# Projection and mixer of the last sequence with plain float32 products

### Which function is being tuned?

```python
h = tok(x)                                    # table rows times weights
h = h + attn(layernorm(h))                    # 16 heads of 16, causal, rope
h = h + ffn(layernorm(h))
# attn ends in:  y @ wp.T + bp
# ffn:
x_prev = shift(x, 1)                          # zeros before the first token
xr = mu_r * x + (1 - mu_r) * x_prev
xk = mu_k * x + (1 - mu_k) * x_prev
r = sigmoid(xr @ W_r.T)
k_act = square(relu(xk @ W_k.T))
out = r * (k_act @ W_v.T)
```

### What was edited?

For the last sequence the products `p`, `r`, `k` and `o` are single float32 products with the unsplit operands. The high and low parts of that sequence's `y`, `r`, `k` and squared activation are no longer made, and their steps are gone from the lists of ScalarE and VectorE (`rh0.3 rh1.3 kh0.3 kh1.3 ah0.3 ah1.3`, and `Z0.3 Z1.3 rl0.3 rl1.3 kl0.3 kl1.3 al0.3 al1.3`); TensorE's and GpSimd's lists are as before. The four unsplit weights are loaded a second time by SyncE into buffers no longer in use: `loadlate.3` stands after `ml.12`, ahead of `sh1.3`, and `loadlast.3` between `mh.14` and `ml.14`. `W_v` is not halved in this copy; the halving moves to the last addition.

```diff
 ORDER, "sp":
-... yo.10 mh.12 ml.12 sh1.3 sl1.3 mh.13 ml.13 yo.11 rb.8 ... rb.11 mh.14 ml.14 mh.15 ml.15 out1.1 ...
+... yo.10 mh.12 ml.12 loadlate.3 sh1.3 sl1.3 mh.13 ml.13 yo.11 rb.8 ... rb.11 mh.14 loadlast.3 ml.14 mh.15 ml.15 out1.1 ...
 ORDER, "act", end:
-U3.15 U4.15 U5.15 z0.2 y.15 z1.2 Z1.3 rh0.2 rh1.2 n20.3 z0.3 kh0.2 r0.2 z1.3 rh0.3 kh1.2 k0.2 r1.2 rh1.3 kh0.3 ah0.2 k1.2 r0.3 sq1.2 kh1.3 ah1.2 k0.3 ah0.3 sq0.3 k1.3 r1.3 ah1.3 sq1.3
+U3.15 U4.15 U5.15 z0.2 y.15 z1.2 Z1.3 rh0.2 rh1.2 n20.3 z0.3 kh0.2 r0.2 z1.3 kh1.2 k0.2 r1.2 ah0.2 k1.2 r0.3 sq1.2 ah1.2 k0.3 sq0.3 k1.3 r1.3 sq1.3
 ORDER, "dve", end:
-n20.2 Z0.3 Y.14 mix0.2 n21.2 Y.15 mm0.2 Z1.3 mm1.2 p0.3 s20.3 p1.3 s21.3 n21.3 mix0.3 mm0.3 rl0.3 mm1.3 rl1.3 kl0.3 sq0.2 al0.2 kl1.3 al1.2 al0.3 o0.2 o1.2 al1.3 o0.3 f0.3 o1.3 f1.3
+n20.2 Y.14 mix0.2 n21.2 Y.15 mm0.2 mm1.2 p0.3 s20.3 p1.3 s21.3 n21.3 mix0.3 mm0.3 mm1.3 sq0.2 al0.2 al1.2 o0.2 o1.2 o0.3 f0.3 o1.3 f1.3
@@ -231,6 +229,9 @@
         mix_hi, mix_lo = ((sb(f"mix_{x}", [P, KC, T], F32R), qk[:, 0]) for x, qk in (("hi", qk_hi), ("lo", qk_lo)))
         y_hi, y_lo = (mix_hi[0], x_hi), (mix_lo[0], x_lo)
         gate = (sb("gate", [P, TB, C]), emb[:].rearrange("p t c -> p (t c)")[:, 0:TB * C].rearrange("p (t c) -> p t c", t=TB))
+        wp_late = wtok[:].rearrange("p k c -> p (k c)")[:, 0:KC * C].rearrange("p (k c) -> p k c", k=KC)
+        wr_late, wk_late = (rope[:, j, :].rearrange("p (k c) -> p k c", k=KC) for j in range(2))
+        wv_late = vx[0][:].rearrange("p t h d -> p (t h d)")[:, 0:KC * C].rearrange("p (k c) -> p k c", k=KC)
         ytok = h
         neg = h1[0][0:2].rearrange("p t c -> p (t c)")[:, 0:T]
         ln = [dict(stats=sb(f"ln_stats{j}", [P, TB, 6]), mv=sb(f"ln_mv{j}", [P, TB, 2]),
@@ -276,6 +277,7 @@
         sq_done, fin_done = ([[sem(f"{s}{x}{u}") for u in range(2)] for x in "fl"] for s in ("sq_done", "fin_done"))
         zero_set = sem("zero_set")
         stored = sem("stored")
+        late_in, last_in = sem("late_in"), sem("last_in")
 
         stage = probs[0].rearrange("p a b c -> p (a b c)")[:, 0:KC * 3 * C].rearrange("p (k c) -> p k c", k=KC)
         flat = probs[1].rearrange("p a b c -> p (a b c)")
@@ -337,6 +339,17 @@
                     sp.dma_start(to, of.rearrange("(k p) c -> p k c", p=P)).then_inc(rest_in, 16)
                 for to, of in ((bvcol[:], b_v), (bprow, b_p), (muc[:], mu)):
                     sp.dma_start(to, of).then_inc(rest_in, 16)
+            elif item == "loadlate":
+
+                sp.wait_ge(filled, max(place(name, b) for name in ("h0", "h1")))
+                for name in ("R0", "I0", "R1", "I1"):
+                    sp.wait_ge(*read_out(name, b))
+                for to, of in ((wp_late, w_p), (wr_late, w_r), (wk_late, w_k)):
+                    sp.dma_start(to, of.rearrange("(k p) c -> p k c", p=P)).then_inc(late_in, 16)
+            elif item == "loadlast":
+
+                sp.wait_ge(pv_done, TB * NG * b)
+                sp.dma_start(wv_late, w_v.rearrange("(k p) c -> p k c", p=P)).then_inc(last_in, 16)
             elif item == "neg":
 
                 sp.wait_ge(neg_set, 1)
@@ -552,23 +565,33 @@
             elif item[0] in "pro":
                 u = int(item[1])
                 n = own(b)
-                a_hi, a_lo, w_hi, w_lo = {"p": (y_hi[n], y_lo[n], wp_hi, wp_lo), "r": (mix_hi[n], mix_lo[n], wr_hi, wr_lo),
-                                          "o": (mix_hi[n], mix_lo[n], wv_hi, wv_lo)}[item[0]]
-                slot_free(pe, item, key)
-                if item[0] == "p":
-                    if b == 0:
-                        pe.wait_ge(rest_split, 2)
-                    if n:
+                slot_free(pe, item, key)
+                if n:
+                    w, x = {"p": (wp_late, y), "r": (wr_late, mix_r[n]), "o": (wv_late, mix_k[n])}[item[0]]
+                    products = [(w, x, k) for k in range(KC)]
+                    if item == "p0":
+                        pe.wait_ge(late_in, 48)
+                    if item[0] == "p":
                         pe.wait_ge(*read_out("Z0", b))
                         pe.wait_ge(*read_out("Z1", b))
+                    elif item[0] == "r":
+                        pe.wait_ge(*read_out(f"z{u}", b))
                     else:
+                        pe.wait_ge(sq_done[n][u], 1)
+                        pe.wait_ge(last_in, 16)
+                else:
+                    a_hi, a_lo, w_hi, w_lo = {"p": (y_hi[n], y_lo[n], wp_hi, wp_lo), "r": (mix_hi[n], mix_lo[n], wr_hi, wr_lo),
+                                              "o": (mix_hi[n], mix_lo[n], wv_hi, wv_lo)}[item[0]]
+                    products = [(w, x, k) for w, x in ((w_hi, a_hi), (w_lo, a_hi), (w_hi, a_lo)) for k in range(KC)]
+                    if item[0] == "p":
+                        if b == 0:
+                            pe.wait_ge(rest_split, 2)
                         for c in range(KC):
                             pe.wait_ge(y_lo_done[c], b + 1)
-                elif item[0] == "r":
-                    pe.wait_ge(lo_done[n]["r"][u], turn(b) + 1)
-                else:
-                    pe.wait_ge(lo_done[n]["a"][u], turn(b) + 1)
-                products = [(w, x, k) for w, x in ((w_hi, a_hi), (w_lo, a_hi), (w_hi, a_lo)) for k in range(KC)]
+                    elif item[0] == "r":
+                        pe.wait_ge(lo_done[n]["r"][u], turn(b) + 1)
+                    else:
+                        pe.wait_ge(lo_done[n]["a"][u], turn(b) + 1)
                 for j in range(2):
                     tb = 2 * u + j
                     for m, (w, x, k) in enumerate(products):
@@ -579,8 +602,12 @@
                 u = int(item[1])
                 slot_free(pe, item, key)
                 n = own(b)
-                pe.wait_ge(lo_done[n]["k"][u], turn(b) + 1)
-                products = [(w, x, k) for w, x in ((wk_hi, mix_hi[n]), (wk_lo, mix_hi[n]), (wk_hi, mix_lo[n])) for k in range(KC)]
+                if n:
+                    pe.wait_ge(*read_out(f"z{u}", b))
+                    products = [(wk_late, mix_k[n], k) for k in range(KC)]
+                else:
+                    pe.wait_ge(lo_done[n]["k"][u], turn(b) + 1)
+                    products = [(w, x, k) for w, x in ((wk_hi, mix_hi[n]), (wk_lo, mix_hi[n]), (wk_hi, mix_lo[n])) for k in range(KC)]
                 for c in range(KC):
                     for m, (w, x, k) in enumerate(products):
                         mm = pe.matmul(bank(item, key)[:, TH * c:TH * c + TH], w[:, k, P * c:P * c + P], x[:, k, TH * u:TH * u + TH],
@@ -705,7 +732,8 @@
             elif item in ("Z0", "Z1"):
                 c = int(item[1])
                 act.wait_ge(filled, place(item, b))
-                act.activation(y_hi[1][:, c, :], bank(item, key), ACT.Copy).then_inc(hi_done[1]["y"], 1)
+                act.wait_ge(y_lo_done[c], b)
+                act.activation(y[:, c, :], bank(item, key), ACT.Copy).then_inc(emptied[SLOT[item, key]], 1)
             elif item in ("yh0", "yh1"):
                 c = int(item[2])
                 act.wait_ge(y_norm, KC * b + c + 1)
@@ -730,7 +758,10 @@
                 u = int(item[1])
                 act.wait_ge(filled, place(item, b))
                 n = own(b)
-                act.wait_ge(lo_done[n]["r"][u], turn(b) + 1)
+                if n:
+                    act.wait_ge(filled, place(f"r{u}", b))
+                else:
+                    act.wait_ge(lo_done[n]["r"][u], turn(b) + 1)
                 act.activation(mix_r[n][:, :, TH * u:TH * u + TH], bank(item, key).rearrange("p (c t) -> p c t", c=KC),
                                ACT.Relu).then_inc(emptied[SLOT[item, key]], 1)
             elif item in ("z0", "z1"):
@@ -751,7 +782,8 @@
             elif item in ("sq0", "sq1"):
                 u, n = int(item[2]), own(b)
                 act.wait_ge(*read_out(f"k{u}", b))
-                act.wait_ge(lo_done[n]["k"][u], turn(b) + 1)
+                if not n:
+                    act.wait_ge(lo_done[n]["k"][u], turn(b) + 1)
                 act.activation(mix_k[n][:, :, TH * u:TH * u + TH], mix_r[n][:, :, TH * u:TH * u + TH], ACT.Square).then_inc(sq_done[n][u], 1)
             elif item[0] == "n":
                 normalise(act, item, key)
@@ -801,7 +833,8 @@
                 u = int(item[2])
                 engine.wait_ge(*read_out(f"k{u}", b))
                 n = own(b)
-                engine.wait_ge(lo_done[n]["k"][u], turn(b) + 1)
+                if not n:
+                    engine.wait_ge(lo_done[n]["k"][u], turn(b) + 1)
                 half = mix_r[n][:, :, TH * u:TH * u + TH]
                 engine.tensor_tensor(mix_k[n][:, :, TH * u:TH * u + TH], half, half, ALU.mult).then_inc(sq_done[n][u], 1)
             elif item in ("yn0", "yn1"):
@@ -819,7 +852,11 @@
                 engine.wait_ge(*read_out(f"o{u}", b))
                 n = own(b)
                 half = gate[n][:, 2 * u:2 * u + 2, :]
```

(11 more changed lines are left out.)

### What does the profiler show before the change?

How to read it: one execution, slowest core, us unless ns; L and a number is a source line. 1 busy time by engine, 2 the same in 40 slices (tenths; PEclk the granted TensorE clock), 3 DMA queues, 4 the chain that set the end, 5 groups by cost and what they waited for, 6 DMA issues and landing times.

```text
span 289.8 us, 6099 instructions; the slowest of 8 cores (281.4 to 289.8 us)
## 1 busy us (share of the span) xinstructions
PE 263.2 (91%) x2085; PEld 172.0 (59%) x2085; DVE 216.5 (75%) x546; ACT 167.3 (58%) x262; POOL 169.8 (59%) x211
## 2 busy tenths in 40 slices
PE   8689669899999998999999999999999998978992
PEld 3257446675645454646666657566447666447892
DVE  6315332599988979978989876988994996586955
ACT  1034313441379837497667877627897767743870
POOL 4237703886365865653868557776884676746521
PEclk9799988999999999999999999999999999999998
DMA  5989976212501733511710351263153112000004
GB/s 115 137 68 222 87 58 159 61 42 84 147 3 37 208 76 113 161 45 40 201 28 20 98 158 42 60 184 114 35 148 93 46 43 75 3 1 2 0 3 144
DMA packets 19668, 24.35 MB, mean 84 GB/s; under 512 B 6853, under 2 KB 11030, under 8 KB 19638
## 3 DMA queue, kind: packets, MB, share of 16 engines
q1 hardware_dynamic: 17910, 19.64, 25.1%
q0 software_dynamic: 768, 2.75, 9.6%
q10 hardware_dynamic: 960, 1.57, 2.1%
HBM read 7.17 MB, written 2.20 MB: 32 GB/s over the span
## 4 chain that ended last, share of the span: by engine, by line
PE 49%; DMA 17%; DVE 14%; POOL 6%; issue 5%; ACT 4%; SPq 3%; ACTq 0%; POOLq 0%; DVEq 0%
DMA emb<-in_table,row_id 8%; PE ps_pv L465 7%; DMA inv_dram<-inv_sums 5%; PE ps_L L575 4%; PE ps_C L498 3%; DMA inv_rows<-inv_dram 3%; PE ps_L L520 3%; PE ps_A L498 3%; DVE ps_C L859 3%; PE ps_pv L594 3%; DVE ps_B L859 2%; PE ps_B L451 2%; PE ps_A L451 2%; DVE ps_A L859 2%; ACT probs L653 2%
## 5 line engine op out<-in xcount | busy, mean ns | idle before, releaser
L1010 POOL TENSOR_SCALAR_AFFINE_SELECT probs<-probs 128x512 f32<-128x512 f32 x64 | 41.3, 654 | 41.6 <-ACT probs L653 34.6
L465 PE MATMUL ps_pv<-probs,vx 128*17 128x128 f32 (+3 forms) x512 | 43.2, 437 | 0.5 <-POOL probs L1010 0.4
L653 ACT ACTIVATE probs<-ps_A 128x1024 f32<-128x1024 f32 (+2 forms) x34 | 30.1, 884 | 8.1 <-PE ps_A L451 7.9
L859 DVE CUSTOM_DVE_ANT_0 ps_C<-ps_C,cst 128x512 f32<-128x512 f32 (+1 forms) x52 | 31.5, 645 | 4.0 <-PE ps_C L434 3.9
L653 ACT ACTIVATE probs<-ps_B 128x1024 f32<-128x1024 f32 (+2 forms) x33 | 29.3, 887 | 7.3 <-PE ps_B L451 6.5
L653 ACT ACTIVATE probs<-ps_C 128x1024 f32<-128x1024 f32 (+2 forms) x29 | 25.3, 871 | 10.6 <-PE ps_C L451 7.2
L859 DVE CUSTOM_DVE_ANT_0 ps_B<-ps_B,cst 128x512 f32<-128x512 f32 (+1 forms) x44 | 27.5, 664 | 1.8 <-PE ps_B L434 1.3
L1018 POOL DMA_INDIRECT emb<-in_table,row_id x16 | 16.3, 1017 | 18.0 <-PE ps_B L486 8.2
L859 DVE CUSTOM_DVE_ANT_0 ps_A<-ps_A,cst 128x384 f32<-128x384 f32 (+1 forms) x32 | 18.9, 632 | 2.4 <-PE ps_A L434 2.3
L840 DVE BATCH_NORM_STATS2 ln_stats<-h 128x6 f32<-128x256 f32 x28 | 10.4, 411 | 13.5 <-ACT h L680 13.5
L465 PEld LDWEIGHTS ps_pv<-probs,vx 128*17 128x17 f32 x512 | 10.1, 96 | 17.4 <-issue 8.3
(11 more groups left out here) (356 smaller groups left out, 704.0 us busy)
## 6 DMA issues: line engine op xcount, KB each, us to landing
qs<-qk_hi SPq DMA_DIRECT2D x28, 128.0 KB, 2.5
ks<-qk_hi SPq DMA_DIRECT2D x28, 128.0 KB, 2.6
ks<-qk_lo SPq DMA_DIRECT2D x14, 128.0 KB, 2.4
qs<-qk_lo SPq DMA_DIRECT2D x14, 128.0 KB, 2.5
y<-y_raw SPq DMA_DIRECT2D x48, 32.0 KB
inv_rows<-inv_dram SPq DMA_DIRECT2D x12, 128.0 KB
out_h<-gate SPq DMA_DIRECT2D x6, 256.0 KB, 2.3
probs<-in_w_qkv SPq DMA_DIRECT2D x1, 768.0 KB
```

What stands on the lines that cost most here:

```text
L465: mm = pe.matmul(ps_pv[32 * hd:32 * hd + D + 1, P * sbk:T], vx[par][:, sbk, HG * g + hd, :], probs[sbk][:, hd % 2, hd // 2, :], start=(sbk ...
L653: act.activation(to, src, ACT.Exp, scale=SCALE).then_inc(emptied[SLOT[item, key]], 1)
L859: dve.tensor_tensor_reduce(out=src, in0=src, in1=mask[:, T - width:T], scale=1.0, scalar=LOWEST, op0=ALU.add, op1=ALU.max, accum_out=rowma ...
L1010: pool.affine_select(out=diag, in_=diag, compare_op=ALU.is_ge, fill=0.0, base=0, pattern=[[0, HG], [1, P]], channel_multiplier=-1).then_in ...
```

### How fast was the old version?

| | before |
|---|---|
| time, median of 3 runs (lowest to highest) | 290.25 us (288.27 to 290.54) |
| the profiled execution: span of the slowest core, core 5 | 289.8 us |
| spans of the 8 cores in it | 281.4 to 289.8 us |
| TensorE (PE) busy | 263.2 us, 91% |
| VectorE (DVE) busy | 216.5 us, 75% |
| ScalarE (ACT) busy | 167.3 us, 58% |
| GpSimd (POOL) busy | 169.8 us, 59% |
| chain that ended last, by engine | PE 49%, DMA 17%, DVE 14%, POOL 6%, issue 5%, ACT 4% |

### What happened to the run time?

Change in run time: +0.61%.

The change takes 291.92 us in the median of 20 runs, against 290.47 us for the kernel before, also of 20. The ratio is 1.0061, 95% interval 1.0036 to 1.0086: slower by 0.6%, some 1.8 us. Runs in which one die was held at a lower clock (up to 311 us) are left out of the ratio, though not out of the medians.

The account below looks back on a forecast made before the run. TensorE's blocks from 269.7 us, and single steps it waits for, were taken to set the end. Terms -0.75 + 0.4 + 0.6, about +0.2 us, plus 0.1 us for loads, gave 290.5 us; range 288.4 to 292.4 us, 8 in 10.

Parts of the forecast that it names:

- the work at the end: After the last attention group, TensorE's projection and later product blocks: -0.75 + 0.4 + 0.6, about +0.2 us.
- the block of plain products: On TensorE, four plain float32 products replacing twelve of high and low parts: about 1.78 us against 1.43, 0.4 us more.
- no new wait at the end: Near the end, squares done 2.2 us after the k block; TensorE has two other blocks to run, so no wait.
- Most of this hides; I allow 0.1 us: Three early weight loads in SyncE's list, about 0.6 us each, 768 KB ahead of twelve copies: 0.1 us of cost.
- The forecast's slower side: Copies land behind the loads, attention stalls 2 us, plain products dearer in a row: 293.8 us; slower by over 1%, chance 0.12.

### Why was the prediction right on the whole, and where a step failed?

The forecast was 290.5 us, no change beyond 1%, with 288.4 to 292.4 us as its range. The measured 291.92 us lies inside, 1.4 us above. The width of the range helped: the forecast change was 0.3 us, and the one measured against the kernel before, run beside it, some 1.8 us. **The main cause of the 0.6% is not the products but the place of the three early weight loads in SyncE's list**, ahead of the twelve copies of rotated queries and keys and of the row maxima of head group 13: the kernel before with these loads added and every product unchanged took 1.0101 times the kernel before (1.0043 to 1.0158), and the changed kernel with its loads issued some 24 us later, in a gap of SyncE, 1.0025 times (0.9986 to 1.0065). That second interval holds the change's 1.0061 too. What separates the two is the stretch from SyncE's issue of the maxima of group 12 to TensorE's last transpose of the attention output, in the mean of the cores of one profiled execution: 47.42 us before, 48.11 after, 48.41 with the loads alone and 47.16 with the loads issued later.

- **Right: the work at the end is a wash.** The forecast put the work behind the last transpose of the attention output at +0.2 us, waits saved against longer products. It measured 27.78 us before and 27.71 after, in the mean of the cores. Its parts, from the slowest core of each profile: the projection starts 1.41 us behind the transpose, not 2.16, so -0.75 us as said; from there to the first key block 10.06 us, not 9.70, +0.36 where 0.4 was said; from there to the end of TensorE 16.25 us, not 16.02, +0.23 where 0.6 was said. On these two cores the sum is -0.16 us.
- **A size a little off: the block of plain products.** A block is half of one product, four plain products in place of twelve of high and low parts. It was put at 1.78 us by the embedding's products, and measured 1.73 us (the split block 1.41). Over six blocks the 0.05 us too much make 0.3 us, the larger part of the 0.4 us between 0.6 and 0.23. One product of 256 columns takes 1.73 / 4 = 0.43 us, one float32r product 1.41 / 12 = 0.118 us. The Trainium skill, in FP8 and Floating Point Precision, section TensorE Precision Notes, lists true float32 as four passes through the array; the ratio here, 3.7 to one float32r product, comes near that.
- **Right: no new wait at the end.** The forecast said that the squares would be ready while TensorE had two other blocks to run. TensorE runs without a gap from 269.00 to 285.25 us. VectorE's steps of 0.67 and 1.79 us are gone from the chain of waits, and TensorE's own longer blocks took the place of the second.
- **The step that failed: "Most of this hides; I allow 0.1 us" for the early loads.** The three loads stand ahead of the twelve copies, and the forecast held that they end early enough to cost next to nothing. That term measured 0.69 us on the stretch named above in the profiled execution, 1.1 us in the mean span over the runs (286.8 against 285.7, taken at another time), and 1.8 us on the slowest core by the ratio. The issues themselves were less than forecast, 0.38 to 0.47 us and not 0.6 us each. But SyncE's list is in order. The loads take 1.59 us of it with the gaps between, and before the next send of maxima it had only 1.2 to 1.4 us idle in seven cores and 0.29 us in the eighth. The other part is irregular: an issue that took up to 1.6 us over the usual in 28 of 40 cores of the five kernels with loads there, which no idle time was left to absorb. The forecast compared the end of the copies with the next group's first product, 5.3 us later, and not with SyncE's next step nor with the maxima of the group after. These went out late and TensorE waited for them, up to 1.0 us, or for a late copy, up to 0.6 us; a core's mean share of these waits is 0.50 of the 0.69 us.
- **The forecast's slower side was half right.** It named copies that land behind the loads and plain products dearer than estimated, for 293.8 us. Delayed copies and maxima were the cause, though through SyncE's issues and not through the traffic: with the early loads cut to a sixteenth of their bytes the stretch was 49.07 us, and with an eighth of their bytes and packets 48.76 us. Plain products were cheaper than estimated.

What stays open: why one issue of SyncE's now and then takes 0.2 to 1.6 us more. It happens without loads ahead of it, in 4 of 16 cores, but less than with them, in 28 of 40, and neither fewer bytes nor fewer packets of the loads made it rarer. Whether the number of issues brings it on was not tried apart. Also, moving only the last of the four loads, from between the two sends of the maxima of group 14 to behind them, gained nothing that the profile shows: the stretch was 48.57 us.

### What carries over to other kernels?

An engine that issues DMAs in a fixed order is a resource like the others: before a transfer is put into its list, look for idle time ahead of its next issue that somebody waits for, and count irregular issues too, not only the load's landing. A transfer wanted 48 us later belongs in the widest gap of that list; here the same four loads cost 0.69 us of a core's path in one place and nothing that could be seen in another. And replacing three fast products by one slow one, with the steps that split the operands, gained nothing here, where TensorE is what the end waits for: the two waits saved, 0.75 and 1.40 us, came back as 0.3 us on each of seven blocks.

### What did the runs show of the hardware?

- In the row of loads and copies ahead of the maxima of group 13, an issue of a DMA took SyncE 0.36 to 0.63 us, and irregularly up to 2.2 us. The Trainium skill, in DMA: Bandwidth & Descriptors, section Issuing engines are not separate DMA queues, says that the time to initiate a DMA is usually small relative to the DMA itself. Here the copies of queries and keys land 2.8 to 3.5 us (medians of core 0 after the change) after an issue of 0.6 us, which agrees for one copy. For a row of fifteen issues it does not: their 9.2 us in core 4 after the change set the time of the sixteenth.
- The length of an issue hardly followed the size: a weight load of 256 KB and one of 16 KB in as many packets took 0.38 to 0.48 us, and one of 32 KB in 16 rows 0.36 to 0.42 us.
- TensorE was granted its full clock throughout the plain products (2.4 GHz), as in the split ones before. Busy times of core 5 before and of core 4 after the change, from the first key block on, and of core 4 also ahead of it (us; PE, PEld, DVE, ACT, POOL, then granted clock, DMA share, GB/s):

```profile
...
269.73:285.75 16.02, 14.60 (x120) 14.15 (x120) 11.90 (x18) 10.05 (x19) 5.08 (x4) 1.00 0.10 34
...
```

```profile
...
269.00:285.20 16.20, 16.20 (x96) 14.65 (x96) 6.80 (x13) 6.60 (x13) 4.63 (x4) 1.00 0.07 25
258.90:269.00 10.10, 8.65 (x53) 7.17 (x53) 7.58 (x22) 4.78 (x9) 6.82 (x12) 1.00 0.01 2
...
```

PE is busy for 14.60 of 16.02 us before and for all 16.20 us after; there the last stretch has nothing left to win but in TensorE's own work.
